# Indices computed a tile further ahead, and the weighted rows of a sample summed on TensorE, in a four-layer convolution and attention network

## The chip, the cores and the metric

The kernel runs on one core of one Trainium2 chip. The metric is the device time of one execution in microseconds (us). TensorE is PE in the rows (PEld its weight loads), VectorE DVE, ScalarE ACT, GpSimd POOL, SyncE SP.

## The reference

`x` has 8 images of 56 x 56 tokens with 128 channels, float32. Four layers follow one another; T = 25088 tokens in all.

```python
# layer 0: deformable convolution, then an MLP, per token
xp = x @ w_in + b_in
h = gelu(batchnorm(depthwise_3x3(x)))
offset = h @ w_off + b_off          # 4 groups x 9 points x 2
mask = softmax(h @ w_msk + b_msk)   # 4 groups x 9 points
# per token, group and point: 4 corners of xp (zero padded), bilinear weights
y = sum_over_points(mask * bilinear(xp, position + offset)) @ w_out + b_out
x = x + gamma1 * layer_norm(y); x = x + gamma2 * layer_norm(mlp(x))
# layer 1, per image: 3x3 convolution of the group norm
x = x + (conv3x3(group_norm(x)) + bias) @ W
# layer 2, per image: linear attention q * sum_t(k * v), then 64 experts that take their top 8 tokens
t = t + q * kv;  t = t + experts(layer_norm(t))
# layer 3, per image: full softmax attention over 3136 tokens, then 8 routed experts, top 2
t = t + softmax(u u^T) u;  t = t + routed(t)
```

## The kernel before

A first phase (lines 65 to 224, some 470 us, untouched) writes `patch_table` to HBM: for each padded position and group the 128 values of its four corners. It also writes the features h, transposed.

The second phase, `images`, runs two kinds of work side by side. The 196 tiles of 128 tokens carry layer 0. The images carry layers 1 to 3, and image n starts when its last tile is stored (24 or 25 tiles per image).

One tile t on its engines, by names in the code:
- SP loads `featT` (line 564). PE multiplies it with `w_om` into `front_bank` (L654). VectorE computes the position, `idx` (L1122 to L1143), and from ScalarE's exp the 36 x 4 weights `wts` (L1146 to L1156), which lie in the same bank.
- GpSimd starts 36 indirect DMAs (L629), one for each group and point, from `patch_table` into `got[:, t % 2]`. It waits for `idx_ready` of t and for `sampled` of t - 2, since `got` has two buffers.
- VectorE multiplies `got` by the weights (L1188, 4608 elements for each partition) and reduces it over 9 points and 4 corners to the 128 channels of `samp` (L1190).
- PE turns `samp` in `back_bank` (L664), multiplies by `w_out` (L667); VectorE adds, normalises (L1196, L1166 to L1176); PE turns x1 (L671), multiplies (L675, L681), VectorE finishes (L1205) and SP stores `x2`.

One image: turn and group norm, convolution (L691), keys, values and queries (L709), gate, pooling, two series of 64 expert products over a ring of eight weight slots (L854, L865), scatter (L741), then attention: for each of 7 chunks of 448 queries 28 steps of scores (L750, L752), exp on ScalarE into `wide` (L1080), and mix (L761). Behind each chunk its routed experts follow (L935), whose results VectorE adds to `xt` (L1394) before PE may write the bank again.

What sets the order: each engine's program is one fixed sequence. `weave` merges its threads by the plan time that each `yield` gives. `gathered_at(t)` is 45.3 x (t + 1), the plan time at which tile t has been gathered; `Plan(n)` gives those of image n. These numbers wait for nothing. They only set which instruction stands ahead of which on an engine. So stage lengths in `Plan` set how many tiles are laced into a stage: its length over 45.3.

```python
for t in range(TILES):                        # GpSimd
    pool.wait_ge(idx_ready, t + 1)
    if t >= 2:
        pool.wait_ge(sampled, t - 1)
    for k in range(GP): pool.indirect_dma_start(...)
```

Of the kernel before, what the change touches and what calls it, by code (L numbers as in the profile page):

```python
# [6 lines left out]
U32 = mybir.dt.uint32  # L7
# [279 lines left out]
class Plan:  # L287


    def __init__(self, n):  # L290
        self.load = gathered_at(last_tile(n)) + 33
        self.turn = self.load + 12
        self.stat = self.turn + 19
        self.conv = self.stat + 7
        self.row = 12.5
        self.kv = self.conv + 8 * self.row + 7
        self.query = self.kv + 3
        self.gate = self.query + 99
# [11 lines left out]
    def expert(self, i):  # L310
        return (self.hidden if i < EXPERTS else self.outs) + 1.6 * (i % EXPERTS)
# [12 lines left out]
def images(nc, io, patch_table, feat_dram, x2_dram, out_dram):  # L324

    with ExitStack() as ctx:
# [26 lines left out]
        idx = sb("idx", [P, 2, GP], U32)  # L353
# [99 lines left out]
        sampled = sem("sampled")  # L453
        samp_turned = sem("samp_turned")
# [105 lines left out]
        with nc.Block() as block:  # L560
            @block.sync
            def _(sp):
# [29 lines left out]
                def rest():  # L592
                    yield -99.0
                    sp.dma_start(kernelT[:, 0:9 * C], io["kernelT"]).then_inc(img_landed.sem, 16)
                    for n in range(N):
# [13 lines left out]
                        for j in range(CHUNKS):  # L609
                            yield at.route(j) + 58  # L610
# [3 lines left out]
                weave(tiles(), rest())  # L614
# [5 lines left out]
            def _(pool):  # L620
# [14 lines left out]
            def _(pe):  # L635
# [130 lines left out]
                def rest():  # L766
                    yield -90.0
# [745 lines left out]
```

## Time and profile before

| | us |
|---|---|
| median of 3 runs | 11374.1 (11373.14 to 11378.6) |
| profiled execution, its own time | 11354.14 |
| its span, first to last instruction | 11352.3 |
| mean granted TensorE clock | 0.709 |

The profile is of one execution. A busy share says how long an engine executed, not whether it set the time. A float32 product is recorded as two matmuls. Where an engine waited for several semaphores, the one that came last is named.

### The profile page before, as it was taken

How to read it: one execution, taken by the hardware profiler on the slowest of the kernel's cores; microseconds unless marked ns; L12 is line 12 of the kernel's file. 1: busy time of each engine (PE TensorE's matmuls, PEld its weight loads, DVE VectorE, ACT ScalarE, POOL GpSimd, SP SyncE). 2: the span in 40 equal slices, each digit the busy share in tenths (PEclk: the TensorE clock that was granted, in tenths of full speed). 3: DMA queues.
4: the chain of work that ended last, by engine and by line, in shares of the span. 5: the costliest groups of instructions: out<-in, count | busy, mean ns of one | idle time of the engine just before them, and what ended most of it. 6: DMA issues, size and time to landing. Idle time of an engine off the chain costs nothing.

```text
span 11352.3 us, 118018 instructions
## 1 busy us (share of the span) xinstructions
PE 7797.8 (69%) x40268; PEld 6258.6 (55%) x40268; DVE 6198.5 (55%) x14803; ACT 3369.1 (30%) x6215; POOL 6677.2 (59%) x7063
## 2 busy tenths in 40 slices
PE   7411126887597847886598847886598847886898
PEld 5311115765386625765396626764396626764776
DVE  5344456456645666556746556566646556465223
ACT  6311112243214422243214422243214422333122
POOL 0277777665766567655766577655766577654000
PEclk8755556598657966598658965697658965697679
DMA  5322222411251123411251123411251123311210
GB/s 200 137 57 57 58 70 83 133 50 47 70 162 50 47 67 91 126 48 49 70 164 51 46 69 102 114 48 49 68 162 51 47 68 109 107 48 53 75 38 6
DMA packets 551306, 893.02 MB, mean 79 GB/s; under 512 B 147392, under 2 KB 275520, under 8 KB 548684
## 3 DMA queue, kind: packets, MB, share of 16 engines
q0 software_dynamic: 225792, 462.87, 14.9%
q1 hardware_dynamic: 323800, 410.21, 11.9%
q10 hardware_dynamic: 1152, 12.85, 0.3%
q8 instruction: 303, 4.96, 0.2%
q14 instruction: 259, 2.12, 0.1%
HBM read 788.10 MB, written 97.26 MB: 78 GB/s over the span
## 4 chain that ended last, share of the span: by engine, by line
PE 48%; DVE 24%; POOL 11%; ACT 7%; issue 6%; DMA 0%; DVEq 0%; ACTq 0%; POOLq 0%; SPq 0%
POOL got L629 11%; PE bank L761 9%; PE bank L854 8%; PE bank L865 7%; DVE samp L1190 7%; PE bank L750 6%; DVE got L1188 5%; PE bank L935 3%; PE bank L691 3%; PE bank L752 2%; DVE xt L1394 2%; PE back_bank L681 2%; PE back_bank L675 2%; ACT L1080 1%; PE bank L639 1%
## 5 line engine op out<-in xcount | busy, mean ns | idle before, releaser
L629 POOL DMA_INDIRECT got<-patch_table,idx x7056 | 6673.8, 946 | 3312.9 <-issue 2107.6
L761 PEld LDWEIGHTS bank<-rows,wide 112*112 112x112 f32 x12544 | 1617.9, 184 | 655.4 <-ACT wide L1080 451.1
L761 PE MATMUL bank<-rows,wide 112*112 112x129 f32 x12544 | 1737.6, 283 | 332.7 <-ACT wide L1080 332.5
L1190 DVE TENSOR_REDUCE samp<-got 128x128 f32<-128x4608 f32 x196 | 1556.1, 7939 | 6.7
L1188 DVE TENSOR_TENSOR got<-got,front_bank 128x4608 f32<-128x4608 f32 x196 | 969.8, 4948 | 541.6 <-DMA got<-patch_table,idx 540.3
L750 PE MATMUL bank<-flat 128*112 128x448 f16 x4704 | 1213.6, 368 | 5.6 <-ACT peak L1073 5.6
L1080 ACT ACTIVATE wide<-bank 112x448 f32<-112x448 f32 x1568 | 812.3, 542 | 1071.3 <-PE bank L752 1067.6
L1394 DVE SCALAR_TENSOR_TENSOR xt<-bank,share,xt 112x128 f32<-112x128 f32 x1792 | 627.3, 350 | 775.0 <-PE bank L935 727.4
L865 PEld LDWEIGHTS bank<-hE,ring 128*128 128x128 f32 x4096 | 885.8, 333 | 8.4 <-ACT hE L1057 8.4
L865 PE MATMUL bank<-hE,ring 128*128 128x1 f32 x4096 | 875.7, 349 | 7.7 <-ACT hE L1057 7.7
L854 PEld LDWEIGHTS bank<-pooledT,ring 128*128 128x128 f32 x4096 | 877.9, 331 | 3.8 <-ACT pooledT L1054 3.8
L854 PE MATMUL bank<-pooledT,ring 128*128 128x1 f32 x4096 | 870.0, 348 | 2.4 <-ACT pooledT L1054 2.4
L654 PE MATMUL front_bank<-c_w_om,featT 128*128 128x108 f32 x392 | 122.6, 411 | 1034.5 <-DVE got L1188 832.9
L935 PE MATMUL bank<-c_r_w,u4T 128*112 128x512 f32 x896 | 549.0, 698 | 385.5 <-DVE xt L1394 306.0
L958 ACT COPY sampT<-back_bank 128x128 f32<-128x128 f32 x196 | 51.3, 262 | 2535.3 <-PE back_bank L664 2535.3
L654 PEld LDWEIGHTS front_bank<-c_w_om,featT 128*128 128x128 f32 x392 | 96.5, 287 | 1098.7 <-issue 1096.5
L750 PEld LDWEIGHTS bank<-flat 128*112 128x112 f16 x4704 | 610.6, 136 | 129.4 <-issue 40.1
L1205 DVE TENSOR_TENSOR y<-back_bank,c_b_fc 128x128 f32<-128x128 f32 x196 | 56.6, 289 | 972.0 <-PE back_bank L681 971.5
L752 PE MATMUL bank<-peak,minus 128*112 128x448 bf16 x1568 | 573.8, 366 | 0.0
L1196 DVE TENSOR_TENSOR y<-back_bank,c_b_out 128x128 f32<-128x128 f32 x196 | 56.7, 289 | 899.5 <-PE back_bank L667 898.0
L691 PE MATMUL bank<-rows,fused 128*128 128x448 f32 x1008 | 439.5, 596 | 7.6 <-DVE rows L1262 7.6
L935 PEld LDWEIGHTS bank<-c_r_w,u4T 128*112 128x112 f32 x896 | 156.7, 197 | 520.2 <-DVE xt L1394 413.0
(219 smaller groups left out, 10495.1 us busy)
## 6 DMA issues: line engine op xcount, KB each, us to landing
ring<-in_e_w SPq DMA_DIRECT2D x1024, 256.0 KB, 3.1
got<-patch_table,idx POOLq DMA_INDIRECT x7056
patch_table<-patch SPq DMA_DIRECT2D x224, 256.0 KB, 2.0
image<-in_xT SPq DMA_DIRECT2D x8, 1822.0 KB, 7.8
features<-feat ACTq DMA_DIRECT2D x8, 1568.0 KB, 8.4
featT<-features SPq DMA_DIRECT2D x196, 64.0 KB
xin<-in_x SPq DMA_DIRECT2D x196, 64.0 KB
x_dram<-x SPq DMA_DIRECT2D x196, 64.0 KB
```

What stands on the lines that cost most here:

```text
L629: pool.indirect_dma_start(got[:, t % 2, k], None, patch_table.rearrange("r (g c) -> (r g) c", g=GROUPS), bass.IndirectOffsetOnAxis(ap=idx[ ...
L691: mm = nc.tensor.matmul(bank[j % 2][:, 0:CT], fused[:, k, :], grows[:, r:r + CROWS, k % 3:k % 3 + W], start=(k == 0), stop=(k == 8))
L750: nc.tensor.matmul(bank[g % 3][0:TT, 0:CT], a[:, t * TT:(t + 1) * TT], b[:, j * CT:(j + 1) * CT], start=(a is b), stop=False)
L752: nc.tensor.matmul(bank[g % 3][0:TT, 0:CT], minus1[:], peak[:, j * CT:(j + 1) * CT], start=False, stop=True).then_inc(score_ready.sem, 1)
L761: mm = nc.tensor.matmul(bank[3 + a // 2][0:TT, (a % 2) * V1:(a % 2 + 1) * V1], E[:, g % 4, a * TT:(a + 1) * TT], val[:, t, :], start=(t == ...
L854: mm = nc.tensor.matmul(bank[0][:, e * 4 + c:e * 4 + c + 1], ring[:, g % SLOTS, c * P:(c + 1) * P], pooledT[:, e:e + 1], start=True, stop= ...
L865: mm = nc.tensor.matmul(bank[1][:, e:e + 1], ring[:, g % SLOTS, c * C:(c + 1) * C], hE[:, e * 4 + c:e * 4 + c + 1], start=(c == 0), stop=( ...
L935: nc.tensor.matmul(bank[5][0:TT, 0:4 * C], u4T[:, a * TT:(a + 1) * TT], cst["r_w"][:, k * 4 * C:(k + 1) * 4 * C], start=True, stop=True)\
L1080: S.activation(E[:, g % 4], bank[g % 3][0:TT, 0:CT], ACT.Exp).then_inc(E_ready.sem, 1)
L1188: V.tensor_tensor(v, v, w, ALU.mult).then_inc(weighted, 1)
L1190: V.tensor_reduce(samp[:].rearrange("p (g c) -> p g c", g=GROUPS), got[:, s].rearrange("p (g k) (q c) -> p g c (k q)", g=GROUPS, q=4), AX. ...
L1394: ins = V.scalar_tensor_tensor(x, bank[5][0:TT, e * C:(e + 1) * C], share[:, a, 4 * k + e:4 * k + e + 1], x, ALU.mult, ALU.add)
```

## The change

- `idx` has three buffers. PE's `w_om` product, VectorE's position work and ScalarE's exp of tile t stand one tile earlier in the order (at `gathered_at(t - 3)` instead of `t - 2`); the weights of a tile are computed just ahead of the next tile's positions. SP's `featT` load is a thread of its own.
- After VectorE's multiply, PE adds up the nine points: nine products of the 128 x 128 identity with 512 columns of `got`, gathered in `back_bank`. VectorE reduces only the four corners, 512 elements, out of that bank. `got[:, t % 2]` is free (`summed`) after PE's products.
- `Plan` has other lengths: the convolution rows 10.5 for 12.5, a query step 10 for 13, an expert product 1.9 for 1.6, an attention chunk 62 for 58.
- The order of the work before the first tile changes too (`rest` of SP, PE and ScalarE at -300 and -290), and the turns of an image stand 1.8 apart for 2.5, as the statistics of them do. Steps of the queries (L818 to L829) use `at.ask` likewise.

```diff
         self.load = gathered_at(last_tile(n)) + 33
-        self.turn = self.load + 12
-        self.stat = self.turn + 19
+        self.turn = self.load + 11
+        self.stat = self.turn + 14
         self.conv = self.stat + 7
-        self.row = 12.5
+        self.row = 10.5
         self.kv = self.conv + 8 * self.row + 7
         self.query = self.kv + 3
-        self.gate = self.query + 99
+        self.ask = 10.0
+        self.gate = self.query + 7 * self.ask + 8
         self.pool = self.gate + 24
         self.hidden = self.pool + 3
-        self.outs = self.hidden + 106
-        self.scatter = self.outs + 106
+        self.product = 1.9
+        self.outs = self.hidden + 64 * self.product + 4
+        self.scatter = self.outs + 64 * self.product + 4
         self.attend = self.scatter + 71
-        self.chunk = 58.0
+        self.chunk = 62.0
         self.step = self.chunk / IT
 
     def route(self, j):
         return self.attend + self.chunk * (j + 1)
 
     def expert(self, i):
-        return (self.hidden if i < EXPERTS else self.outs) + 1.6 * (i % EXPERTS)
+        return (self.hidden if i < EXPERTS else self.outs) + self.product * (i % EXPERTS)
...
-        idx = sb("idx", [P, 2, GP], U32)
+        idx = sb("idx", [P, 3, GP], U32)
...
+        summed = sem("summed")
...
+                def fronts():
+                    for t in range(TILES):
+                        yield gathered_at(t - 5) + 10
+                        if t >= 2:
+                            sp.wait_ge(om_ready, t - 1)
+                        load_feat(t)
+
                 def tiles():
-                    yield -100.0
+                    yield -150.0
                     for t in range(2):
-                        load_feat(t)
                         load_x(t)
                     for t in range(TILES):
-                        if t + 2 < TILES:
-                            yield gathered_at(t) - 12
-                            sp.wait_ge(om_read, t + 1)
-                            load_feat(t + 2)
...
-                weave(tiles(), rest())
+                weave(fronts(), tiles(), rest())
...
-                        pool.wait_ge(sampled, t - 1)
+                        pool.wait_ge(summed, t - 1)
                     for k in range(GP):
                         pool.indirect_dma_start(got[:, t % 2, k], None,
                                                 patch_table.rearrange("r (g c) -> (r g) c", g=GROUPS),
-                                                bass.IndirectOffsetOnAxis(ap=idx[:, t % 2, k:k + 1], axis=0))\
+                                                bass.IndirectOffsetOnAxis(ap=idx[:, t % 3, k:k + 1], axis=0))\
...
-                        yield gathered_at(t - 2) + 6
+                        yield gathered_at(t - 3) + 6
                         pe.wait_ge(feat_landed[t % 2], 16 * (t // 2 + 1))
+                        if t >= 3:
+                            pe.wait_ge(weighted, t - 2)
                         if t >= 2:
-                            pe.wait_ge(weighted, t - 1)
+                            pe.wait_ge(weights_ready, 2 * (t - 1))
                         if t:
                             pe.wait_ge(om_read, t)
-                            pe.wait_ge(weights_ready, 2 * t)
                         nc.tensor.matmul(ps_om, featT[:, t % 2], cst["w_om"][:], start=True, stop=True)\
                             .then_inc(om_ready, 1)
 
                 def backs():
                     for t in range(TILES):
                         now = gathered_at(t)
-                        yield now + 13.2
-                        pe.wait_ge(sampled, t + 1)
+                        yield now + 5
+                        pe.wait_ge(weighted, t + 1)
                         if t:
                             pe.wait_ge(m_read, t)
+                        for k in range(POINTS):
+                            mm = nc.tensor.matmul(back_bank[:], cst["ident"][:],
+                                                  got[:, t % 2].rearrange("p (g k) x -> p k g x", g=GROUPS)[:, k],
+                                                  start=(k == 0), stop=(k == POINTS - 1))
+                        mm.then_inc(summed, 1)
+                        yield now + 15.2
+                        pe.wait_ge(sampled, t + 1)
                         nc.tensor.transpose(back_bank[:, 0:P], samp[:], cst["ident"][:]).then_inc(samp_turned, 1)
-                        yield now + 14.2
+                        yield now + 16.2
...
-                                yield at.query + 13 * j + 6.5
+                                yield at.query + at.ask * j + 5.5
...
-                        yield gathered_at(t - 2) + 32
+                        yield gathered_at(t - 3) + 35
...
-                    for t in range(TILES):
-                        s = t % 2
-                        now = gathered_at(t - 2)
-                        yield now + 30
-                        dve.wait_ge(om_ready, t + 1)
...
-                        if t >= 2:
-                            dve.wait_ge(gathered[s], 16 * GP * (t // 2))
-                        V.tensor_tensor(idx[:, s], lin[:], cst["group_col"][:], ALU.add).then_inc(idx_ready, 1)
-                        yield now + 33.5
-                        dve.wait_ge(exp_ready, t + 1)
...
+                    for t in range(TILES + 1):
+                        yield gathered_at(t - 3) + 30
+                        if t:
+                            corner_weights(t - 1)
+                        if t < TILES:
+                            yield gathered_at(t - 3) + 33
+                            positions(t)
+
+                def positions(t):
+                    dve.wait_ge(om_ready, t + 1)
+                    V.tensor_tensor(om[:], ps_om, cst["b_om"][:], ALU.add).then_inc(om_read, 1)
+                    dve.wait_ge(om_read, t + 1)
...
+                    if t >= 3:
+                        dve.wait_ge(gathered[(t - 3) % 2], 16 * GP * ((t - 3) // 2 + 1))
+                    V.tensor_tensor(idx[:, t % 3], lin[:], cst["group_col"][:], ALU.add).then_inc(idx_ready, 1)
+
+                def corner_weights(t):
+                    s = t % 2
+                    dve.wait_ge(exp_ready, t + 1)
+                    dve.wait_ge(om_ready, min(t + 2, TILES))
+                    if t >= 2:
+                        dve.wait_ge(weighted, t - 1)
+                    fc.link(V.tensor_reduce(ssum[:], ex[:], AX.X, ALU.add))
...
-                        if t + 1 < TILES:
-                            dve.wait_ge(om_ready, t + 2)
+                        dve.wait_ge(om_ready, min(t + 3, TILES))
                         v = got[:, s].rearrange("p k (q c) -> p (k q) c", q=4)
                         w = wts[:, s].rearrange("p k q -> p (k q)").unsqueeze(2).to_broadcast([P, GP * 4, CG])
                         V.tensor_tensor(v, v, w, ALU.mult).then_inc(weighted, 1)
-                        dve.wait_ge(weighted, t + 1)
+                        yield now + 14.5
+                        dve.wait_ge(summed, t + 1)
                         V.tensor_reduce(samp[:].rearrange("p (g c) -> p g c", g=GROUPS),
-                                        got[:, s].rearrange("p (g k) (q c) -> p g c (k q)", g=GROUPS, q=4),
+                                        back_bank[:].rearrange("p (g q c) -> p g c q", g=GROUPS, q=4),
                                         AX.X, ALU.add).then_inc(sampled, 1)
-                        yield now + 15
+                        yield now + 17
                         dve.wait_ge(y_ready, t + 1)
                         dve.wait_ge(x_landed[s], 16 * (t // 2 + 1))
                         bc.link(V.tensor_tensor(y[:], back_bank[:, P:P + C], cst["b_out"][:], ALU.add))
                         stats()
-                        yield now + 17
+                        yield now + 18.5
```

## Rows read from the trace of the kernel before

**Rows 1.** Page, part 1: busy us (share of span) and instructions by engine.
```profile
PE 7797.8 (69%) x40268; PEld 6258.6 (55%) x40268; DVE 6198.5 (55%) x14803; ACT 3369.1 (30%) x6215; POOL 6677.2 (59%) x7063
```

**Rows 2.** Waits, whole span: us in total, times, longest us.
```profile
POOL got L629 <- issue: 2107.6, 6915, 0.3
POOL got L629 <- DVE idx L1143: 1205.3, 141, 23.9
...
DVE got L1188 <- DMA got<-patch_table,idx: 540.3, 40, 39.4
```

**Rows 3.** Page, part 5: busy us, mean ns, idle time before.
```profile
L629 POOL DMA_INDIRECT got<-patch_table,idx x7056 | 6673.8, 946 | 3312.9 <-issue 2107.6
...
L1190 DVE TENSOR_REDUCE samp<-got 128x128 f32<-128x4608 f32 x196 | 1556.1, 7939 | 6.7
L1188 DVE TENSOR_TENSOR got<-got,front_bank 128x4608 f32<-128x4608 f32 x196 | 969.8, 4948 | 541.6 <-DMA got<-patch_table,idx 540.3
...
L1205 DVE TENSOR_TENSOR y<-back_bank,c_b_fc 128x128 f32<-128x128 f32 x196 | 56.6, 289 | 972.0 <-PE back_bank L681 971.5
```

**Rows 4.** L1188, 540-1600 and 2240-2754: ns min/median/max, first and last start us.
```profile
L1188 DVE TENSOR_TENSOR got<-got,front_bank x23: 4953/4955/4956, 568.1 to 1557.7; 128x4608 f32<-128x4608 f32 x23
...
L1188 DVE TENSOR_TENSOR got<-got,front_bank x9: 4945/4954/4955, 2238.7 to 2696.4; 128x4608 f32<-128x4608 f32 x9
```

**Rows 5.** Stretches: length, busy PE, PEld, DVE, ACT, POOL, clock, DMA, GB/s.
```profile
540.00:1600.00 1060.00, 157.09 (x523) 117.08 (x523) 487.59 (x904) 181.12 (x309) 801.42 (x849) 0.50 0.20 57
1633.00:1675.00 42.00, 12.97 (x54) 10.69 (x54) 21.46 (x32) 9.81 (x18) 31.69 (x34) 0.50 0.53 140
1675.00:1790.00 115.00, 85.95 (x260) 46.95 (x261) 78.97 (x224) 30.46 (x59) 84.45 (x89) 0.87 0.20 57
1790.00:1926.00 136.00, 72.37 (x305) 54.47 (x304) 94.95 (x232) 40.98 (x73) 101.33 (x108) 0.58 0.20 56
1926.00:2171.00 245.00, 241.11 (x1129) 239.70 (x1128) 98.56 (x165) 36.05 (x61) 164.36 (x175) 0.50 0.62 179
2171.00:2240.00 69.00, 40.70 (x130) 24.00 (x130) 53.66 (x172) 23.97 (x49) 42.99 (x47) 0.50 0.17 49
2240.00:2754.00 514.00, 435.62 (x2767) 349.58 (x2768) 302.61 (x806) 216.01 (x379) 306.90 (x325) 0.93 0.18 48
2754.00:2883.00 129.00, 43.02 (x131) 25.24 (x129) 84.24 (x199) 27.93 (x48) 86.84 (x93) 0.54 0.20 56
10505.00:10582.00 77.00, 68.86 (x218) 36.17 (x219) 29.14 (x119) 13.71 (x29) 0.00 (x0) 0.98 0.00 1
10582.00:10645.00 63.00, 42.62 (x237) 31.04 (x235) 33.52 (x117) 16.99 (x33) 0.00 (x0) 0.76 0.00 1
10645.00:10863.00 218.00, 216.42 (x1026) 216.21 (x1025) 0.71 (x3) 1.91 (x3) 0.00 (x0) 0.51 0.48 145
10906.00:11298.00 392.00, 381.98 (x2566) 310.19 (x2567) 116.05 (x464) 130.56 (x245) 0.00 (x0) 0.99 0.02 4
```

**Rows 6.** Waits of PE in attention, 2240 to 2754.
```profile
PE bank L761 <- ACT wide L1080: 46.1, 26, 9.7
PE bank L935 <- DVE xt L1394: 19.9, 4, 10.2
PE bank L935 <- DVE xt L1385: 9.5, 2, 5.5
```

**Rows 7.** Timeline in attention: start, us; in brackets the idle time before.
```profile
4895.31 1.20 PE L935 MATMUL bank<-c_r_w,u4T 128*112 128x512 f32 x1 [10.19 <-DVE xt L1394]
```

**Rows 8.** Convolution of image 7, 10504 to 10508 and 10509 to 10519.
```profile
L691 PE MATMUL bank<-rows,fused x5: 597/954/1086, 10504.9 to 10508.0; 128*128 128x448 f32 x5
...
L691 PE MATMUL bank<-rows,fused x28: 537/538/539, 10508.8 to 10519.0; 128*128 128x448 f32 x28
```

**Rows 9.** Expert products, 5702 to 5705.5 and 5707 to 5717.
```profile
L854 PE MATMUL bank<-pooledT,ring x30: 250/250/271, 5702.2 to 5705.5; 128*128 128x1 f32 x30
...
L854 PE MATMUL bank<-pooledT,ring x49: 352/352/352, 5706.7 to 5716.9; 128*128 128x1 f32 x49
```

More of the change, by code:

```diff
@@ L592, in rest @@
                 def rest():
-                    yield -99.0
+                    yield -300.0
                     sp.dma_start(kernelT[:, 0:9 * C], io["kernelT"]).then_inc(img_landed.sem, 16)
@@ L609, in rest @@
                         for j in range(CHUNKS):
-                            yield at.route(j) + 58
+                            yield at.route(j) + 59
                             expert_read.wait(sp, n, (j + 1) * CH * 2)
@@ L766, in rest @@
                 def rest():
-                    yield -90.0
+                    yield -290.0
                     pe.wait_ge(img_landed.sem, 16)
@@ L776, in rest @@
                         for j in range(CHUNKS):
-                            yield at.turn + 2.5 * j
+                            yield at.turn + 1.8 * j
                             if j == 0:
@@ L817, in rest @@
                             if j + 1 < CHUNKS:
-                                yield at.query + 13 * j + 6.5
+                                yield at.query + at.ask * j + 5.5
                                 query(n, j + 1)
-                            yield at.query + 13 * j + 7
+                            yield at.query + at.ask * j + 6
                             u2_ready.wait(pe, n, j + 1)
@@ L824, in rest @@
                             turn(lambda a: cols(2, a), lambda a: u2[:, j * CH + a, :], TT).then_inc(u2_turned.sem, 1)
-                            yield at.query + 13 * j + 9
+                            yield at.query + at.ask * j + 8
                             u2T_ready.wait(pe, n, j + 1)
@@ L867, in rest @@
                             mm.then_inc(w_used, 1)
-                        yield at.outs + 104
+                        yield at.scatter - 2
                         oeT_ready.wait(pe, n, 1)
@@ L955, in backs @@
                         now = gathered_at(t)
-                        yield now + 13.6
+                        yield now + 15.6
                         act.wait_ge(samp_turned, t + 1)
                         S.copy(sampT[:], back_bank[:, 0:P]).then_inc(sampT_ready, 1)
-                        yield now + 16
+                        yield now + 18
                         root(2 * t + 1)
@@ L988, in rest @@
                 def rest():
-                    yield -90.0
+                    yield -290.0
                     act.wait_ge(fuse_ready, 1)
@@ L1025, in rest @@
                         for j in range(CHUNKS):
-                            yield at.query + 13 * j + 3
+                            yield at.query + at.ask * j + 3
                             root3(n, CHUNKS + j + 1)
-                            yield at.query + 13 * j + 8
+                            yield at.query + at.ask * j + 7
                             u2_turned.wait(act, n, j + 1)
                             S.copy(u2T[:, j % 2], bank[2][:, 0:CT]).then_inc(u2T_ready.sem, 1)
-                            yield at.query + 13 * j + 10.5
+                            yield at.query + at.ask * j + 9.5
                             gate_ready.wait(act, n, j + 1)
@@ L1057, in rest @@
                         S.activation(hE[:], hb[:], ACT.Gelu).then_inc(gelu_ready.sem, 1)
-                        yield at.outs + 105
+                        yield at.scatter - 1
                         oe_turned.wait(act, n, 1)
@@ L1285, in rest @@
                             if j < CHUNKS:
-                                yield at.query + 13 * j + 2
+                                yield at.query + at.ask * j + 2
                                 q_ready.wait(dve, n, j + 1)
@@ L1289, in rest @@
                                 token_stats(j)
-                                yield at.query + 13 * j + 4
+                                yield at.query + at.ask * j + 4
                                 token_norm(n, j, CHUNKS + j + 1, lambda a: u2[:, j * CH + a, :], u2_ready)
                             if j:
-                                yield at.query + 13 * j + 6
+                                yield at.query + at.ask * j + 6
                                 glog_ready.wait(dve, n, j)
@@ L1313, in rest @@
                             .then_inc(hidden_biased.sem, 1)
-                        yield at.outs + 103
+                        yield at.scatter - 3
                         dve.wait_ge(w_used, (2 * n + 2) * EXPERTS)
```

51 lines of the change are left out of this document (24 added, 27 removed).

## Prediction, made before the changed kernel ran

> **What bounds the kernel now.** I read the page first. No engine is busy for more than 69% of the span and GpSimd, which starts the gathers, for 59% [rows 1]. The view of waits names two suspects [rows 2]: GpSimd waits 1205 us for `idx`, in 141 of 196 tiles, and VectorE waits 540 us for gathers. A gather costs 946 ns [rows 3] and 0.30 us of issue (2107.6 us over 6915 waits, [rows 2]), so a tile needs 36 x 1.25 = 45 us on GpSimd. That is the floor of a tile, and 196 x 45 + 1205 is the whole tile phase, 9,980 us. The first reading would be: `idx` is late, so indices earlier save 1205 us.
>
> The stretches say otherwise. From 540 to 1600 us, before the first image has any later work, tiles follow at (1557.7 - 568.1)/22 = 45.0 us; in attention they follow at (2696.4 - 2238.7)/8 = 57.2 us [rows 4]. What is longer there is not the gather. The table of stretches cuts the work on image 0 at each stage's first instruction; the lower rows are the same stages for image 7, when no tiles are left [rows 5]. One image takes 42 + 115 + 136 + 245 + 69 + 514 + 129 = 1250 us for 24 tiles, where 24 x 45 is 1080. The loss lies in attention (514 us for 406 planned), the expert products (245 for 212) and the convolution. In the products PE is busy 241 of 245 us, in attention 436 of 514, and ACT 216 and VectorE 303 of the same 514. So PE's in-order stream is the bound in these stages. VectorE passes late through its own order and `idx` is late with it: a symptom of the PE-paced stream, not a cause.
>
> How PE's time in attention divides: alone, the stage takes 392 us and PE is busy 382. Beside nine tiles it is 514 and 436 [rows 5]. A tile thus adds (436 - 382)/9 = 6.0 us of busy PE and (78 - 10)/9 = 7.6 us of idle PE. PE's waits show the idle part [rows 6]: 46 us for ACT's `wide`, 29 us for VectorE's `xt`. The longest, 10.2 us, ends when VectorE comes out of the multiply (4.9 us) and reduce (7.9 us) [rows 3, 7]: VectorE is gone for 12.9 us, expert results are not read, and PE stands.
>
> **The change, part by part.**
>
> Removed on VectorE: the reduce over 4608 elements, 7939 ns [rows 3]. Added: one over 512, by that row 7939 x 512/4608 = 0.88 us; lower bound the 289 ns of a 128-column operation out of PSUM [rows 3], upper bound twice 0.88. I take 0.9. VectorE's block falls from 12.9 to 5 us, then 0.9 us separately. By the Trainium skill, "VectorE: DVE Perf Modes" (the perf-mode tier table and the errata table), a reduce runs at one element per cycle of 0.96 GHz, plus 120 cycles out of PSUM; that would make the old one 4.8 us and the new one 0.66 us. The trace disagrees for the old one (7.94 us; the multiply at 4.95 us agrees), and for the sum of terms it makes 0.2 us a tile, hidden.
>
> Added on PE: nine float32 products of 512 columns, recorded as two matmuls each. In the convolution a record of 448 columns takes (10519.0 - 10508.8)/27 = 0.378 us at 2.4 GHz and (10508.0 - 10504.9)/4 = 0.775 us at 1.2 GHz, where PE had been idle before [rows 8]. Times 512/448 and 18 records: 7.8 us at full clock, 15.9 us at half. The clock is 0.93 in attention, 0.87 in the convolution, 0.50 to 0.58 elsewhere [rows 5]. In rows 8 the clock rose within five records of such a stream, so a burst that starts at half costs 5 x 0.89 + 13 x 0.43 = 10.0 us; I take 10.2 there and 8.5 in the convolution, 8.0 in attention. The expert products that follow a burst inherit the clock: 0.114 us a record ((5705.5 - 5702.2)/29) against 0.2125 ((5716.9 - 5706.7)/48) [rows 9]; one stretch of 30 records gives 3.0 us back, I take 2.6.
>
> The plan moves where tiles fall: tiles in a stage are planned length / 45.3. New lengths: load to convolution 32, convolution 94, query and pooling 105, products 251, scatter 71, attention 434, the rest 100 (routes 60, slack 40) = 1087.
>
> Stage by stage, each the larger of tiles x 45 and (stage alone + tiles x its PE cost per tile):
> - load: 0.7 tiles. Before, 42 for 38 planned; now 36.
> - convolution: PE alone 69; a tile costs (86 - 69)/2.43 = 7.0 before, plus 8.5; 69 + 2.08 x 15.5 = 101 busy, plus hand-overs: 110.
> - query, gate, pool: 43 + 2.32 x (10.3 + 10.2) = 91 busy, under the gathers' 105: 107.
> - products: a tile costs (245 - 218)/4.68 = 5.8; now 218 + 5.54 x (5.8 + 10.2 - 2.6) = 292.
> - scatter: 71, gathers.
> - attention: 9.58 tiles. Busy 6.0 + 8.0. The idle 7.6 falls: the part behind VectorE's block loses its 8 us; what hangs on ACT's turns and on the new wait for `weighted` stays; I take 2.5. 392 + 9.58 x 16.5 = 550.
> - rest: 100, gathers.
> Sum 1266.
>
> Earlier indices: GpSimd starts gather t once `summed` of t-2 is there, and can be two whole tiles ahead where the stream is slower than 45 us (2 x 57 - 45 - 15 = 54 us at the end of attention). Before, GpSimd waited 1205/141 = 8.5 us each time, at most 23.9 [rows 2], so it never had that lead. That lead is spent in the rest, load and convolution, where the gathers were the bound: about 27 us, and 8 in the scatter. 1266 - 35 = 1231, against 1250: -19 for each of seven images, -133 us. The first 25 tiles run at the gathers' 45 us in either kernel; image 7's convolution to its end (11,352 - 10,505 = 847 us) has no tiles. At both ends a tile's chain is some 5 us longer (10 us sum for 7 us of reduce, and hand-over): +10. Total about -125.
>
> Costed at nothing: idx in three buffers and weights a tile later are the same instructions at other places, VectorE is idle 40% of attention. The `featT` load moves to SP's own thread and waits for `om_ready`: behind it in SP's queue are x2 stores and ring loads; the cover is that PE passes that matmul earlier in the plan than SP, and that eight ring slots lie between a load and its use. If that cover goes, PE waits for the ring in the products. The new wait for `summed` stops VectorE in front of the layer norm; behind it stand route reads, which PE, in its burst, does not need yet. PE's wait for `weighted` holds up scores and mixes; it costs PE whatever VectorE is late.
>
> The profiled execution took 11,354 us (span 11,352); the median of the runs is 11,374, 20 us above. 11,374 - 125 is 11,249; I say 11,240.
>
> **Rivals.**
> A, slower: PE, already the bound, takes the sum in full and its idle time does not shrink, because the wait for VectorE's reduce becomes one for its multiply at plan time +5. Idle 7.6 in place of 2.5 is 9.58 x 5.1 = 49 us an image: 11,240 + 343 = 11,580. It decides from an idle of 4.4 us a tile (125/7/9.58 = 1.9 over 2.5). For it: PE's 241 of 245 in the products. Against it: the 10.2 us wait ends exactly with VectorE's block. By the Trainium skill, "Perfetto Trace Analysis" (Identifying the Most-Contended Engine), one relieves the most contended engine first; this change loads it. The trace agrees that weight loads fill 240 of 245 us there.
> B, clearly faster: the bursts also hold the clock up in the stages at 0.5 (products a further 3 us a tile, 17 us an image), idle falls to 1 (14), the lead is worth 15 more: -46 x 7 = 10,920.
> C, the gathers are the only bound: all of the 1205 us goes less what the floor keeps: 11,374 - 7 x 170 = 10,180. Speaks against it: PE's added 200 us an image.
> D, no effect: gains and sum cancel, 11,374 +- 23.
>
> **How the numbers follow.** Forecast case (11,080 to 11,350) 0.47, A 0.25, B 0.16, C 0.03, D 0.09. One measurement of this kernel tells from no change what is over 0.2%, 23 us. Faster: 0.47 + 0.16 + 0.03, some of it near zero: 0.65; same 0.09; slower 0.26. The likeliest case's own range is 11,080 to 11,350; the range that holds 8 in 10 reaches to B and to A: 10,910 to 11,560. The ends of unknown costs: bursts wholly at half clock with nothing given back, 5.54 x 8.3 = 46 us an image, +322 (beyond A's end only with A).
>
> **What would show it.** Right: attention near 550 us for 9 to 10 tiles, idle PE there near 35 us, products near 146 us each, the wait for `idx` gone and replaced by one for `summed` on GpSimd, the sum's records at 0.43 us in attention. Wrong: idle PE in attention still near 70 us, or the sum at over 12 us in the products, or PE waits for ring loads.

## The result, and the profile after

The change makes the kernel slower: 11,727.5 us (median of 4 runs, 11,715.7 to 11,750.0) against 11,373.6 us (4 runs on the same chip), a ratio of 1.032 [1.0295, 1.0346]. That is 354 us more, where the forecast was 133 us less; the time lies outside the stated range, on its slower side. The profiled execution took 11,728.9 us, its span 11,727.1.

First the page of the kernel after: busy time by engine, and the groups that answer to [rows 1, 3]. Line 671 is the new sum, line 1213 the new reduce.

```profile
PE 9150.3 (78%) x43796; PEld 6682.0 (57%) x43796; DVE 4787.4 (41%) x14803; ACT 3351.3 (29%) x6194; POOL 6681.8 (57%) x7063
...
L671 PE MATMUL back_bank<-got,c_ident 128*128 128x512 f32 x3528 | 1820.7, 677 | 838.8 <-DVE got L1210 838.8
...
L1210 DVE TENSOR_TENSOR got<-got,front_bank 128x4608 f32<-128x4608 f32 x196 | 970.0, 4949 | 324.1 <-DMA got<-patch_table,idx 322.5
L1213 DVE TENSOR_REDUCE samp<-back_bank 128x128 f32<-128x512 f32 x196 | 134.5, 686 | 1501.4 <-PE back_bank L671 1499.9
```

VectorE lost what it was to lose: 1,422 us of reduces (1,556 to 134.5). PE is busy for 1,353 us more. The sum's own records take 1,821 us, so the rest of its work became 468 us shorter; the mean granted clock is 0.788 for 0.709. The new reduce takes 0.69 us, where 0.9 was taken. By the Trainium skill, "VectorE: DVE Perf Modes" (the errata table), it would be 0.66 us, an estimate from one element a cycle and 120 cycles more out of PSUM; the trace agrees within 5%. The multiply is the same.

The wait of GpSimd over the whole span, in us, times and longest, that answers to [rows 2]:

```profile
POOL got L634 <- PE back_bank L671: 1517.0, 153, 23.5
```

GpSimd's wait for `idx` is gone, and it waits 1,517 us for PE's sum in its place, more than the 1,205 us before. Stage by stage, image 2 (24 tiles) of the kernel after, with the columns of [rows 5]: load, convolution, query to pooling, products, scatter, attention, rest.

```profile
4276.00:4308.00 32.00, 16.32 (x55) 9.61 (x55) 16.55 (x35) 5.85 (x11) 24.38 (x26) 0.66 0.57 168
4308.00:4432.00 124.00, 98.95 (x303) 51.60 (x303) 54.18 (x190) 31.15 (x61) 80.37 (x86) 0.91 0.18 49
4432.00:4549.00 117.00, 81.62 (x327) 55.18 (x327) 70.29 (x222) 36.13 (x64) 83.83 (x89) 0.70 0.20 54
4549.00:4835.00 286.00, 278.62 (x1248) 242.80 (x1248) 71.03 (x195) 40.04 (x72) 185.72 (x198) 0.61 0.56 159
4835.00:4912.00 77.00, 48.35 (x157) 28.28 (x156) 46.13 (x177) 26.64 (x53) 51.94 (x55) 0.61 0.19 52
4912.00:5470.00 558.00, 502.80 (x2946) 374.59 (x2947) 246.73 (x813) 214.37 (x377) 325.95 (x345) 0.97 0.17 47
5470.00:5580.00 110.00, 57.58 (x168) 31.43 (x165) 54.93 (x191) 28.30 (x48) 73.78 (x78) 0.66 0.20 56
```

Together 1,304 us against the 1,250 of before and the 1,266 of the forecast (1,231 with its lead). The large stages came near the forecast: products 286 for 292, attention 558 for 550. In attention two errors cancel: busy PE is 503 us, where 382 + 9.58 x 14 = 516 were forecast, and idle PE 55 us (78 before), where 10 + 9.58 x 2.5 = 34 were. The small stages did not come near: convolution 124 for 110, query 117 for 107, scatter 77 for 71, rest 110 for 100.

The sum itself, by the stretches of the convolution and attention of image 0 and of the products of image 2 (only line 671; length, PE, weight loads, clock):

```profile
1675.00:1798.00 123.00, 20.18 (x36) 8.20 (x36) 0.93 0.19 53
2268.00:2828.00 560.00, 80.68 (x180) 34.70 (x180) 0.97 0.17 47
...
4549.00:4835.00 286.00, 60.68 (x108) 25.26 (x108) 0.61 0.56 159
```

At 18 records a tile these are 2, 10 and 6 tiles: 10.1, 8.1 and 10.1 us a tile, forecast 8.5, 8.0 and 10.2. The price of the sum was right. PE's waits in attention (2268 to 2828), which answer to [rows 6]:

```profile
PE bank L774 <- ACT wide L1093: 35.9, 28, 3.2
PE back_bank L684 <- DVE x L1199: 7.1, 6, 3.2
PE bank L948 <- DVE xt L1417: 6.9, 4, 2.3
...
PE back_bank L671 <- DVE got L1210: 1.7, 1, 1.7
```

The 10 us waits behind VectorE's block have gone, as the forecast had it, and the wait of the sum for the multiply, on which rival A rested, is 1.7 us.

### The profile page after: what moved, and what is told of

It is laid out like the page before. It is cut to its first block, busy times and chain, and to the rows that moved or that the text cites. A ratio compares the mean times of both kernels' runs of the same rounds, so it can differ in the third digit from the quotient of the medians.

```text
span 11727.1 us, 125254 instructions
## 1 busy us (share of the span) xinstructions
PE 9150.3 (78%) x43796; PEld 6682.0 (57%) x43796; DVE 4787.4 (41%) x14803; ACT 3351.3 (29%) x6194; POOL 6681.8 (57%) x7063
## 4 chain that ended last, share of the span: by engine, by line
PE 57%; DVE 13%; POOL 12%; issue 6%; ACT 6%; DMA 1%; DVEq 0%; ACTq 0%; POOLq 0%; SPq 0%
PE back_bank L671 13%; POOL got L634 12%; PE bank L774 9%; PE bank L878 7%; PE bank L867 6%; PE bank L763 6%; PE bank L704 3%; DVE got L1210 3%; PE bank L948 3%; PE bank L765 2%; DVE xt L1417 2%; PE back_bank L688 1%; ACT L1093 1%; PE back_bank L694 1%; PE bank L644 1%
## 5 line engine op out<-in xcount | busy, mean ns | idle before, releaser
L671 PE MATMUL back_bank<-got,c_ident 128*128 128x512 f32 x3528 | 1820.7, 677 | 838.8 <-DVE got L1210 838.8
L774 PEld LDWEIGHTS bank<-rows,wide 112*112 112x112 f32 x12544 | 1582.4, 180 | 588.5 <-ACT wide L1093 367.9
L671 PEld LDWEIGHTS back_bank<-got,c_ident 128*128 128x128 f32 x3528 | 763.5, 221 | 1803.5 <-issue 916.1
L763 PE MATMUL bank<-flat 128*112 128x448 f16 x4704 | 1187.3, 361 | 16.2 <-DVE flat L1353 15.5
L878 PEld LDWEIGHTS bank<-hE,ring 128*128 128x128 f32 x4096 | 808.5, 307 | 7.7 <-issue 6.7
L867 PEld LDWEIGHTS bank<-pooledT,ring 128*128 128x128 f32 x4096 | 797.9, 302 | 17.5 <-ACT pooledT L1067 10.8
L878 PE MATMUL bank<-hE,ring 128*128 128x1 f32 x4096 | 799.1, 330 | 1.0 <-ACT hE L1070 1.0
L867 PE MATMUL bank<-pooledT,ring 128*128 128x1 f32 x4096 | 787.0, 326 | 9.5 <-ACT pooledT L1067 9.5
L1213 DVE TENSOR_REDUCE samp<-back_bank 128x128 f32<-128x512 f32 x196 | 134.5, 686 | 1501.4 <-PE back_bank L671 1499.9
L948 PE MATMUL bank<-c_r_w,u4T 128*112 128x512 f32 x896 | 510.7, 654 | 122.5 <-DVE xt L1417 113.4
L684 PE MATMUL back_bank<-c_ident,x 128*128 128x128 f32 x196 | 78.9, 403 | 386.2 <-DVE x L1199 386.2
```

The lines of the kernel that those rows point to most:

```text
L671: mm = nc.tensor.matmul(back_bank[:], cst["ident"][:], got[:, t % 2].rearrange("p (g k) x -> p k g x", g=GROUPS)[:, k], start=(k == 0), st ...
L763: nc.tensor.matmul(bank[g % 3][0:TT, 0:CT], a[:, t * TT:(t + 1) * TT], b[:, j * CT:(j + 1) * CT], start=(a is b), stop=False)
L774: mm = nc.tensor.matmul(bank[3 + a // 2][0:TT, (a % 2) * V1:(a % 2 + 1) * V1], E[:, g % 4, a * TT:(a + 1) * TT], val[:, t, :], start=(t == ...
L867: mm = nc.tensor.matmul(bank[0][:, e * 4 + c:e * 4 + c + 1], ring[:, g % SLOTS, c * P:(c + 1) * P], pooledT[:, e:e + 1], start=True, stop= ...
L878: mm = nc.tensor.matmul(bank[1][:, e:e + 1], ring[:, g % SLOTS, c * C:(c + 1) * C], hE[:, e * 4 + c:e * 4 + c + 1], start=(c == 0), stop=( ...
L948: nc.tensor.matmul(bank[5][0:TT, 0:4 * C], u4T[:, a * TT:(a + 1) * TT], cst["r_w"][:, k * 4 * C:(k + 1) * 4 * C], start=True, stop=True)\
```

## The experiments

Each ratio is to the kernel before on the same chip (its medians 11,353 to 11,362 us). In the runs of the kernel after, the kernel before took 11,374 us, 12 to 21 us more; differences to its 11,727 us are therefore good to some 20 us. "Idx", "plan" and "sum" are the three parts of the change; the sum has with it the later places of a tile's own steps (the turn of `samp` +13.2 to +15.2, and so on to the first norm, +17 to +18.5).

**The parts alone.** Before, with only the new numbers of the plan:

```
-        self.row = 12.5
+        self.row = 10.5
...
+        self.ask = 10.0
+        self.product = 1.9
...
+        self.chunk = 62.0
```

> The kernel before with the refitted plan alone; sum and indices as before. Theory S (the sum on PE costs the time): the plan alone moves little, within 60 us of 11,374, since attention alone is 392 us whatever the lengths say and the tiles only move between stages. Rival L (the new lengths cost the time, by packing the convolution and the queries too tightly and starting the next image later): 11,374 plus 200 to 350.

Measured 11,231 us, 0.9882 [0.9865, 0.9899]: -131 us, and neither theory had it. Before, with only the indices and weights further ahead:

```
-                        yield gathered_at(t - 2) + 6
+                        yield gathered_at(t - 3) + 6
...
-                                                bass.IndirectOffsetOnAxis(ap=idx[:, t % 2, k:k + 1], axis=0))\
+                                                bass.IndirectOffsetOnAxis(ap=idx[:, t % 3, k:k + 1], axis=0))\
```

> The kernel before with the indices a tile further ahead alone (three index buffers, featT load in its own thread); old plan, VectorE reduces all 36 x 4 rows. Theory S: the wait for the index goes, but the stream on PE sets the pace in attention and the products; a lead of one tile is spent in the stages that the gathers bound, 20 to 35 us an image: 11,130 to 11,330. Rival N (the index was a symptom with no lead to spend, as the changed kernel's longer stages after attention suggest): within 40 us of 11,374.

Measured 11,195 us, 0.9848 [0.9827, 0.9868]: -166 us, in the range of theory S. Before, with only the sum and its places:

```
+                        for k in range(POINTS):
+                            mm = nc.tensor.matmul(back_bank[:], cst["ident"][:],
...
-                        yield now + 17
+                        yield now + 18.5
```

> The kernel before with the sum of nine products on PE alone; old plan, old index order. Theory S: PE gets 8 to 10 us more a tile, VectorE's block of 12.9 us falls to 5; slower by 350 to 600 us, 11,720 to 11,970, with idle PE in attention down from 78 to some 55 us. Rival L: within 100 us of 11,374.

Measured 11,834 us, 1.0419 [1.0399, 1.0438]: +472 us, in the range of theory S. And the kernel after without the sum, which has VectorE's reduce and the old places again:

```
-                        for k in range(POINTS):
-                            mm = nc.tensor.matmul(back_bank[:], cst["ident"][:],
...
+                        dve.wait_ge(weighted, t + 1)
+                        V.tensor_reduce(samp[:].rearrange("p (g c) -> p g c", g=GROUPS),
```

> The changed kernel without the sum on PE: VectorE reduces all 4608 elements as before; indices ahead and refitted plan stay. Theory S: faster than the kernel before, 11,050 to 11,300. Rival L: about as slow as the changed kernel, 11,600 to 11,750.

Measured 11,138 us, 0.98 [0.9784, 0.9817]: -223 us, as theory S had it. So two parts of the change each make the kernel faster and the third, the one that it is named for, costs 11,727 - 11,138 = 589 us in the changed kernel. Idx and plan together give 223 us without the sum and 11,834 - 11,727 = 106 us with it.

**How much of it is PE's time.** One of the nine products, which leaves eight points out of the sum, and all nine computed twice:

```
-                        for k in range(POINTS):
+                        for k in range(1):
```

> The changed kernel with one of the nine products (eight points are left out of the sum). It keeps every hand-over between VectorE, PE and VectorE, and takes 8/9 of PE's added time away. Theory S (PE's time in the sum costs): the stages where PE is busy fall to the gathers' pace or the work itself: convolution near 110, products 245 to 255 together, attention 500 to 515; 10,700 to 10,900. Rival H (the meeting of the two in-order streams costs, not PE's time): within 150 us of the changed kernel, 11,580 to 11,730.

```
-                        for k in range(POINTS):
+                        for k in 2 * list(range(POINTS)):
```

> The changed kernel with the nine products computed twice, the second series over the first. Theory S: 7.8 to 10 us more of PE a tile, of which the products, the convolution and attention show all: attention 558 + 75 = 633, products 286 + 43, convolution 124 + 16; some 150 to 180 us an image, 12,780 to 12,990. Rival H: the meeting stays as it is, so under 12,200.

Measured 10,675 us, 0.94 [0.9384, 0.9416], 25 us below its range, and 13,068 us, 1.1505 [1.1486, 1.1525], 78 us above its. From 1 to 9 products a product costs 1,052/8 = 131.5 us, from 9 to 18 it costs 1,340/9 = 149 us, and PE is busy 1,281 us (9,150.3 - 7,869.0) and 1,511 us longer. So 82% and 89% of the added work is paid; 25 of the 196 tiles, 13%, lie ahead of the first image's later work, where it costs next to nothing (that work begins at 1,630, 1,635 and 1,652 us). The run with one product is 463 us faster than idx and plan without the sum, though it has the later places: that is what VectorE's relief gives, nearly without work on PE. The stretch of attention of image 2 for 1 product and, in the second fence, for 18:

```profile
4549.00:5040.00 491.00, 436.68 (x2797) 346.19 (x2796) 246.82 (x814) 215.55 (x377) 330.65 (x350) 0.97 0.18 54
```

```profile
5393.00:6032.00 639.00, 584.08 (x3127) 411.36 (x3128) 247.22 (x812) 214.43 (x377) 327.54 (x346) 0.97 0.14 41
```

Idle PE is 54, 55 and 55 us for 1, 9 and 18 products (9 is in the stages above). None of the added work goes into idle time: attention grows by what PE is busy longer, 66 and 81 us.

**The sum where VectorE's block hurts, and nowhere else.** Only the tiles planned into attention take PE's sum; all keep the later places.

```
+def on_pe(t):
+    now = gathered_at(t)
+    return any(at.attend <= now < at.attend + CHUNKS * at.chunk for at in map(Plan, range(N)))
...
+                        if on_pe(t):
```

> The changed kernel with the sum on PE only for tiles whose plan time falls into an attention; VectorE reduces the others whole. Theory S: in attention the sum's 8 us are paid for by the idle time that they remove (551 us without, 558 with), so the loss lies in the other stages: 11,120 to 11,220. If the sum costs the same in attention as elsewhere: 9.6 of 24.5 tiles carry it, 11,138 + 0.39 x 589 = 11,370.

GpSimd waits for `sampled` again in this run. Measured 11,397 us, 1.0036 [1.0021, 1.005]: 177 us above the top of the range, and 27 above the 11,370 of the other case. Not even the stage with the long waits pays for the sum; so the places had to be looked at.

**The later places.** Idx and plan (11,138 us) with VectorE's sum and the later places alone; and the kernel after with the same steps two plan us earlier:

```
-                        yield now + 13.2
+                        yield now + 15.2
...
-                        yield now + 17
+                        yield now + 18.5
```

> Indices ahead and refitted plan, VectorE's whole reduce, no sum on PE: only the places in the order that the change moved with the sum, two plan us later (turn of samp at 15.2 for 13.2, its copy, w_out, the root, y and the first layer norm). Theory Q (a tile's chain moved later costs hand-over time outside attention, which is why the run with the sum in attention alone missed by 200 us): convolution, queries, scatter and rest longer by 3 to 8 us each, 11,260 to 11,380. Rival: the order of these steps costs nothing, within 40 us of 11,138, and the sum costs more in attention than the 7 us that the stages show.

```
-                        yield now + 15.2
+                        yield now + 13.2
...
-                        yield now + 18.5
+                        yield now + 17
```

> The changed kernel whole, with the steps behind the sum two plan us earlier, where they stood before. Theory Q: the 589 us between this kernel and the one without the sum hold some 150 us of places; 11,560 to 11,650. Rival: the sum's end is later than those places anyway, so PE and VectorE now meet with a wait: 11,700 to 11,900.

Measured 11,312 us, 0.9966 [0.9953, 0.9978], which is +174 for places alone, and 11,574 us, 1.0196 [1.0179, 1.0213], which is -153; both lie in the ranges of theory Q. The sum in attention is then worth 11,397 - 11,312 = +85, still a loss; attention of image 2 is 561 us with it and 547 with the later places alone. PE's waits for the first norm's `x`, whole span, first without the later places (idx and plan) and then with them:

```profile
PE back_bank L676 <- DVE x L1191: 190.5, 70, 6.2
```

```profile
PE back_bank L676 <- DVE x L1191: 387.3, 156, 6.0
```

+197 us of waiting, for +174 of time; the kernel after has 386 us there, and with earlier places 200. The norm had been moved to +18.5 while PE's transpose of `x1` stayed at +19, so PE comes there and stands. The places cost outside attention: image 2 of idx and plan against the run with later places has convolution 110 and 119 us, products 246 and 251, attention 551 and 547. The timeline of PE with the later places shows such waits, the first line in the products, where PE has hardly any idle time and, without the later places, no wait for `x`, the second in the scatter (start, us, in brackets the idle time before):

```profile
2017.22 0.48 PE L676 MATMUL back_bank<-c_ident,x 128*128 128x128 f32 x1 [1.43 <-DVE x L1191]
...
2153.71 0.48 PE L676 MATMUL back_bank<-c_ident,x 128*128 128x128 f32 x1 [3.65 <-DVE x L1191]
```

Two runs ask whether it is that distance or lateness as such. The norm and its root alone moved (from idx and plan), and everything behind the norm moved too (from the kernel after):

```
-                        yield now + 16
+                        yield now + 18
                         root(2 * t + 1)
...
-                        yield now + 17
+                        yield now + 18.5
                         norm(g1, b1, xin[:, s], x1[:], 2 * t + 1, x1_ready)
```

> Indices ahead and the new plan, VectorE's sum as before (11,138 us), with two steps alone moved: ACT's root for the first norm from +16 to +18 and VectorE's first norm from +17 to +18.5; everything in front of them and behind them stays. Theory G: the whole price of the later places (174 us in the run that moved seven) lies in this gap: 11,280 to 11,330 us, PE's waits for x at 380 to 390 us. Rival L: a third of it or less, 11,140 to 11,200 us.

```
-                        yield now + 19
+                        yield now + 21
                         pe.wait_ge(x1_ready, t + 1)
...
-                        yield now + 27.5
+                        yield now + 29.5
                         norm(g2, b2, x1[:], x2[:, s], 2 * t + 2, x2_ready)
```

> The changed kernel with every step of a tile's chain behind the first layer norm (the x1 transpose on PE at plan time +19, its copy, the two MLP products, the GELU, the second norm, the store of x2) also two plan us later, so that the distance from the norm to PE's x1 transpose is again that of the kernel before. PE's waits for x of the first norm are 386 us (156 times) in the changed kernel, 257 us (84) in the kernel before, 387 us (156) in the run with only the later places, 200 us (77) in the run with the earlier places. Theory G (the gap: PE was left at its old place while the norm in front of it was moved, so it stands 5 us at a time): 11,540 to 11,620 us, waits for x back at about 200 us. Rival L (it is lateness as such, wherever the distances stay): 11,700 to 11,780 us, the wait only moves to the steps behind.

Measured 11,268 us, 0.9921 [0.9904, 0.9938]: +130, three quarters of the 174, with waits for `x` at 308 us (+117), where 380 to 390 had been expected. And 11,672 us, 1.0281 [1.0263, 1.0298]: only -55 (-34 when each is taken against the kernel before in its own runs), though the waits for `x` fell from 386 to 183. The first is 12 us below the range of the gap and far from that of lateness, the second between the two. So most of the price arises where the norm comes close to that transpose, but giving the distance back by lateness moves most of it to other waits: in the second run those for `hT` rise from 61 to 110 us and those for `wide` from 273 to 318. The fastest version below, treated the same way:

> The version in halves (10,839 us) with every step behind the first norm two plan us later. PE waits 191 us (71 times) for x there, about 70 of it in the first 25 tiles, where the gathers set the pace. Theory G: the rest of that wait, some 120 us, goes: 10,700 to 10,780 us. Rival L: 10,820 to 10,880 us.

Measured 10,872 us, 0.9576 [0.9559, 0.9593], 33 us slower than without: there lateness has it.

**VectorE's block cut up instead.** Idx and plan, no PE sum; multiply and reduce each in two halves, with other work let in between:

```
+                        V.tensor_tensor(v[:, 0:half], v[:, 0:half], w[:, 0:half], ALU.mult).then_inc(halved, 1)
+                        yield now + 3
+                        V.tensor_tensor(v[:, half:], v[:, half:], w[:, half:], ALU.mult).then_inc(weighted, 1)
+                        yield now + 5.5
...
+                        yield now + 9.5
```

> Indices ahead and refitted plan, no sum on PE; VectorE's multiply and its reduce are cut into halves (two groups each) that stand apart in the order (+0, +3, +5.5, +9.5), so that routed-expert reads can come between. If VectorE's block of 12.9 us makes most of PE's idle in attention (11 us a tile beside indices ahead and plan), idle falls to 4 to 7 us a tile, attention from 551 to 500 to 530, and the time to 10,850 to 11,020. If the idle time comes from ScalarE's turns and table loads, it stays within 40 us of 11,138.

Measured 10,839 us, 0.9539 [0.9523, 0.9555], 11 us below its range: the fastest that computes everything, 300 us below idx and plan and 889 below the change. Attention of image 2, idx and plan and then halves:

```profile
4686.00:5237.00 551.00, 444.75 (x2771) 353.59 (x2771) 319.76 (x815) 217.98 (x380) 333.48 (x354) 0.91 0.16 48
```

```profile
4593.00:5098.00 505.00, 432.32 (x2769) 342.84 (x2770) 320.66 (x834) 217.88 (x380) 323.17 (x342) 0.96 0.17 51
```

Idle PE falls from 106 to 73 us with the same work on VectorE, and busy PE by 12 us at the higher clock. Two attempts to go further, a plan with `ask` 8.5 and `chunk` 68, and quarters under that plan:

```
-        self.ask = 10.0
+        self.ask = 8.5
...
-        self.chunk = 62.0
+        self.chunk = 68.0
```

> The halves kernel with an attention chunk of 68 for 62 and a query step of 8.5 for 10: 10.5 tiles for 9.6 lie in attention, where a tile costs (506 - 392)/9.6 = 11.9 us, and fewer in the queries and the rest, where one costs GpSimd's 45. Attention +11, rest and queries -50: 40 us an image, 10,500 to 10,620. Rival: the images then follow so closely that the next one's load waits for the last one's routes, and the gathers' floor of 45 is met nowhere: above 10,750.

```
+                        for g in range(GROUPS):
+                            yield now + 5.5 + 2 * g
...
+                            V.tensor_reduce(out4[:, g:g + 1], rows4[:, g:g + 1], AX.X, ALU.add).then_inc(sampled, 1)
```

> The replanned kernel with VectorE's multiply and reduce in quarters, one group each, at most 2 us a piece. If VectorE's block is still what PE's remaining idle time in attention hangs on (6.7 us a tile with halves), it falls by 2 to 3 us: 10,400 to 10,520. If it is ScalarE's turns and table loads, within 30 us of the halves with the same plan.

Measured 10,885 us, 0.9585 [0.9569, 0.9601], and 10,981 us, 0.9673 [0.9657, 0.9689]. The first lies in its rival's range, the second in neither, and both are slower than the halves. With the new plan image 2 takes 1,181 us as before (attention 22 us more, scatter 9 more, rest 18 less, query 7 less), and images 0 to 6 together 40 us more; quarters add 96 us to that plan.

## Why the prediction was wrong

**What held.** PE's in-order stream is the bound in the products (279 of 286 us busy) and most of attention (503 of 558); GpSimd's wait for `idx` was a symptom there: the wait went and was replaced by a longer one for `summed`. The sum a tile came within 2 us of the forecast, attention and the products within 2%. For attention that was luck: 13 us too much busy time and 21 too little idle time. The end held too: image 7 alone takes 874 us, and 870 before, counted the same way.

**What failed.** Stage by stage the miss of an image is 1,304 - 1,231 = 73 us, and 7 x 73 = 511 accounts for the 11,727 - 11,240 = 487 (images 1, 3 and 5 carry 25 tiles and lose 45 to 55 us each against before, the others 50 to 62). It lies in: rest, load and convolution 266 for 219 (+47, with the 27 us of lead counted in), scatter 77 for 63 (+14, with 8 of lead), query 117 for 107 (+10), attention +8, products -6. Three steps carry it.

1. "That lead is spent in the rest, load and convolution, where the gathers were the bound", 35 us an image. The lead is there: in the second half of image 0's attention GpSimd has issued a tile's last gather 53 to 64 us before the multiply starts, and 22 to 33 us in the kernel before. But with the sum the gathers are no longer the bound in those stages. In the load and convolution of image 2 the waits of GpSimd and the longest ones of VectorE are

```profile
POOL got L634 <- PE back_bank L671: 18.0, 1, 18.0
...
DVE xt L1253 <- PE bank L644: 34.6, 6, 17.0
DVE y L1228 <- PE back_bank L694: 16.0, 2, 13.5
```

and VectorE waits for no gather in the whole of that image. In the kernel before it did so once in image 2, 15.1 us in the load and convolution, and not in the scatter, where the forecast spent 8; the trace of before already showed less to win there than 35 us. GpSimd waits for PE's sum instead, so a lead of the gathers buys nothing there. The indices are worth 166 us alone, which is the forecast's 35 us an image less a third; with the sum in place idx and plan together give 106. I had added the two as if they were independent.

2. The later places of the tile's chain. The forecast named the moved `featT` load, queue and weights, and costed those at nothing, rightly as far as the waits of PE show (none for a ring load); it did not list the steps from the turn to the norm at all. They cost 174 us alone and 153 us in the changed kernel, 22 to 25 us an image, most of it in the wait for `x`, since the step behind was left where it was.

3. "69 + 2.08 x 15.5 = 101 busy, plus hand-overs: 110", and its like for query and scatter. Busy PE was right (99), but PE was idle for 29 us there before (115 - 86, [rows 5]), and I let the burst fill 20 of them. It fills 4: 25 us stay idle. In the query I took 16 us of idle PE for 64 before, and 35 stay. The runs with 1, 9 and 18 products have convolutions of 113, 124 and 140 us, of which PE is idle for 27, 25 and 25: a burst mostly lengthens the stage. That it does so because PE waits for VectorE and ACT there in a chain of short steps is my reading, not shown by a run. Part of this step is the price of the places again: with the earlier ones the convolution takes 118 us.

The balance of the sum, from the runs: nine products at the slope between 1 and 9, 9 x 131.5 = 1,183 us; places +153; so VectorE's relief from the long reduce gave 1,183 + 153 - 589 = 747 us. (An extrapolation to no product; no run has VectorE relieved with no PE work. Measured are the 463 us of the run with one product, which are 747 - 131 - 153.) The halves get 300 us of such relief without any work on PE.

**The rivals.** A had the sign, and its time of 11,580 is 148 us short. Half of its mechanism held: PE takes nearly the full sum. The other half did not: idle PE in attention fell from 78 to 55 us, and the wait for the multiply that was to take its place is 1.7 us there. Yet it fell too little: (55 - 10)/9.58 = 4.7 us a tile is just above the 4.4 at which the prediction let A decide. The rule cited with it from the Trainium skill, "Perfetto Trace Analysis" (Identifying the Most-Contended Engine), says to relieve the most contended engine first, and to judge PE by its weight loads or its share of peak. The traces agree in the products: weight loads fill 240 of 245 us there, and with PE's new work the stage takes 286. Over the whole span the weight loads fill 55%, no more than VectorE and less than GpSimd's 59%, so only the stages name PE. B got one thing right, a higher clock outside attention (0.61 for 0.50 in the products). The forecast's payback of 2.6 us a tile had part of it: the expert products took 160 us less over seven images, 160/7/5.54 = 4.1 us a tile. C and D are out: idx alone gives 166 us of its 1,205, and the change moves the time by 354 us where D allowed 23.

**Slips in the working.** 196 x 45 + 1205 is 10,025, not 9,980. The sum of the terms is 11,249, and 11,240 was said; the 9 us have no reason. An image was taken as 24 tiles and 1,250 us, but images 1, 3 and 5 have 25 tiles and took 1,276 to 1,293. None of these changes the outcome.

**What stays open.** Why the new plan alone gives 131 us is read from its stages only (image 0: query 116 for 136, rest 101 for 129, convolution 110 for 115, and scatter 74 for 69, attention 544 for 514) and not taken apart. When the chain behind the norm is moved too, 204 us less of waiting for `x` bring 55; of the 149 that come back elsewhere two waits show 94.

## What to carry to other kernels

Before work is moved to the engine whose in-order stream sets the pace, price it at nearly its full busy time in every stage, not only in the one whose waits it is to remove; here over four fifths was paid. Try first to cut the long block on the other engine: VectorE's 12.9 us in halves with other work let in between gave 300 us for no work on PE. When steps of a written-out order are moved, list each moved step and the first one behind that was not: the distance between those two is the first place to seek a new wait. A lead in one engine is worth time only where that engine ends last after the change, so gains of parts are not added before the bound of each stage has been named anew.

## What the runs showed of the hardware

The clock outside attention rose with the bursts: 0.50 to 0.61 in the products, and 0.50 to 0.61 from 540 to 1600 us, where nothing but tiles runs. The 8,192 records of the expert products (lines 854 and 865, then 867 and 878) took 1,746 us before and 1,586 after. Idle PE in attention stayed at 54 to 55 us whether a tile brought 1, 9 or 18 products. More pieces of the same VectorE work are not free: quarters cost 96 us over halves under the same plan, though VectorE's busy time rose by only 32 us (6,220.6 to 6,252.8).
